# Attention scores in steps of three key tiles over two PSUM buffers

**Trace summary.** One profiled execution on the slowest core, in us unless ns is written; L12 is line 12 of the kernel. 1 busy time (PEld: TensorE's weight loads), 2 busy tenths in 40 slices (PEclk: granted clock), 3 DMA queues, 4 the chain that ended last, 5 costly groups with the idle time before them and its releaser, 6 DMA issues. The chain is left out here.

```text
span 2652.9 us, 38356 instructions
## 1 busy us (share of the span) xinstructions
PE 2370.1 (89%) x15087; PEld 1347.2 (51%) x15087; DVE 1214.8 (46%) x2496; ACT 1557.2 (59%) x2199; POOL 627.0 (24%) x543
## 2 busy tenths in 40 slices
PE   8699999999999999998788659999499889839998
PEld 4333333333333333333777548888245555528997
DVE  5312222222222222223656636655477777565564
ACT  4389999999999999996432125544222222115554
POOL 0000000000000000000133445766244443433443
PEclk9889999999999999998899779999799989959999
DMA  5463333334333334302100125565300000032442
GB/s 197 151 79 48 49 49 48 49 48 49 48 49 49 48 49 48 49 1 93 69 25 24 56 65 144 133 154 117 80 17 17 17 25 24 33 115 70 111 123 37
DMA packets 107284, 176.18 MB, mean 66 GB/s; under 512 B 18776, under 2 KB 80728, under 8 KB 104024
## 3 DMA queue, kind: packets, MB, share of 16 engines
q1 hardware_dynamic: 87064, 145.61, 25.9%
q0 software_dynamic: 19968, 27.96, 6.0%
q10 hardware_dynamic: 64, 0.07, 0.0%
HBM read 123.96 MB, written 49.18 MB: 65 GB/s over the span
## 5 line engine op out<-in xcount | busy, mean ns | idle before, releaser
L592 ACT ACTIVATE att_ring<-att_scores 128x1024 f32<-128x1024 f32 x896 | 864.3, 1037 | 80.5 <-PE att_scores L655 58.9
L655 PE MATMUL att_scores<-att_qs,att_ks 49*128 49x512 f32 (+3 forms) x2304 | 482.0, 450 | 24.9 <-DMA att_ks<-att_one_row 16.5
L655 PEld LDWEIGHTS att_scores<-att_qs,att_ks 49*128 49x128 f32 x2304 | 209.3, 185 | 563.8 <-ACT att_ring L592 431.9
L680 PE MATMUL att_psO<-att_ring,att_vs 128*32 128x512 f32 x3584 | 478.7, 606 | 2.2
L604 DVE TENSOR_TENSOR att_diag<-att_diag,const_tri 128x256 f32<-128x256 f32 x256 | 104.7, 420 | 599.5 <-ACT att_diag L592 599.5
L735 POOL COPY att_vs<-values_vall 128x544 f32<-128x544 f32 x16 | 10.7, 668 | 971.5 <-PE att_psO L680 971.1
L592 ACT ACTIVATE att_diag<-att_scores 128x1024 f32<-128x1024 f32 (+1 forms) x256 | 171.0, 728 | 22.9 <-PE att_psO L680 16.1
L680 PE MATMUL att_psO<-att_diag,att_vs 128*32 128x384 f32 (+3 forms) x1024 | 144.4, 446 | 0.0
L2072 POOL TENSOR_TENSOR lin_spread<-lin_qsT,const_head 128x1024 f32<-128x1024 f32 x64 | 120.2, 1900 | 71.7 <-issue 36.5
L680 PEld LDWEIGHTS att_psO<-att_ring,att_vs 128*32 128x32 f32 x3584 | 71.2, 108 | 127.3 <-issue 95.4
L2384 PE MATMUL lin_psA<-lin_spread,lin_kexp 128*128 128x512 f32 x256 | 131.4, 640 | 4.4 <-POOL lin_spread L2072 1.2
(11 more groups left out here) (362 smaller groups left out, 3578.9 us busy)
## 6 DMA issues: line engine op xcount, KB each, us to landing
att_qs<-qparts_dram SPq DMA_DIRECT2D x90, 256.0 KB, 9.6
att_ks<-kparts_dram SPq DMA_DIRECT2D x90, 256.0 KB, 20.0
experts_w<-L_ffn_w SPq DMA_DIRECT2D x16, 1024.0 KB, 7.2
qparts_dram<-qkv_part SPq DMA_DIRECT2D x16, 512.0 KB, 4.3
kparts_dram<-qkv_part SPq DMA_DIRECT2D x16, 512.0 KB, 5.0
first_o<-L_ffn_Wg SPq DMA_DIRECT2D x16, 512.0 KB, 3.8
first_o<-L_ffn_Wu SPq DMA_DIRECT2D x16, 512.0 KB, 4.8
first_o<-L_ffn_Wd SPq DMA_DIRECT2D x16, 512.0 KB, 6.6
```

The lines of the kernel that those rows point to most:

```text
L592: nc.scalar.activation(dst, flat(scores[step % BUFS])[:, 0:dst.shape[1]], ACT.Exp).then_inc(p_ok, 1)
L655: ins = t.matmul(flat(scores[(NB * h + u) % BUFS])[:, at:at + GW - q0], ks[h % NSTK][half:half + SROWS + 1, kt * P:(kt + 1) * P], qs[h % N ...
L680: ins = t.matmul(psO[n % 2][32 * c:32 * c + 32, GW - p.shape[1]:], vs[h % 2][:, GT * kg + c, :], p, start=m in STARTS and (qb > 0 or c == ...
```

**Starting point.**

| what | value |
|---|---|
| median of three runs | 2651.55 us (2651.52 to 2654.35) |
| profiled execution | 2654.72 us, span 2652.9 us |
| TensorE (PE) busy over the span | 2370.1 us, 89% |
| ScalarE (ACT) busy over the span | 1557.2 us, 59% |
| exponentials of two full tiles | 896, 1037 ns each; 80.5 us idle before them |
| exponentials of diagonals | 256, 728 ns each; 22.9 us idle before them |
| TensorE, ScalarE busy in each 70 us of attention (290 to 1130 us) | 69.5 us, 64 to 64.4 us, at full granted clock |
| one head (the copy of the values by GpSimd, 67.80 us idle and 0.67 us busy) | 68.5 us |

**Computes.**

```python
x = x + attention0(layernorm(x))     # 16 heads of width 16, causal softmax, 4096 tokens of 256
x = x + routed_and_shared_experts(layernorm(x))
x = x + linear_attention(layernorm(x))
x = x + two_of_eight_experts(layernorm(x))

# attention0, the part that the change touches
q = q / math.sqrt(D)
scores = jnp.einsum('bhqd,bhkd->bhqk', q, k)
scores = jnp.where(causal[None, None], scores, jnp.float32(-jnp.inf))
attn = jax.nn.softmax(scores, axis=-1)
out = jnp.einsum('bhqk,bhkd->bhqd', attn, v)
```

**Patch.** A step has three key tiles and there are two buffers of three banks, in place of two tiles and three buffers of two banks; a diagonal's four tiles (1,280 columns) are one step in place of two; a product may stand beside every step in which one is due, where before two steps lay between products as a rule. A head's places in the ring are counted up to a multiple of three.

```diff
-ST = 2
-BUFS = 3
+ST = 3
+BUFS = 2
 RING = 3 * GT
 DIAG_AT = (0, GW, 2 * GW, 2 * GW - P)
 DIAG_W = 2 * GW + 2 * P
-DIAG_TILES = ((0, 1, 3), (2,))
+DIAG_TILES = (0, 1, 3, 2)
...
             if kt == GT - 1:
-                steps += [(qb, 0), (qb, 1)]
-                products.append((len(steps) + 1, qb, qb))
-    steps += [(0, 0), (0, 1)]
-    products.append((len(steps) + 1, 0, 0))
-    return steps, sorted(products, key=lambda m: m[0]), len(full)
+                steps.append((qb,))
+                products.append((len(steps), qb, qb))
+    steps.append((0,))
+    products.append((len(steps), 0, 0))
+    return steps, sorted(products, key=lambda m: m[0]), -(-len(full) // ST) * ST
...
-        if product_due() and (u - at > 1 or ready[0][0] < u - 3):
+        if product_due():
             product()
-            at = u
         elif b is not None and turns[b] < u:
             turn(b)
         while u == last and (ready or turns):
-            product() if ready else turn(turn_due())
+            product() if ready and block_of(ready[0][1]) != (turn_due() or 0) + 2 else turn(turn_due())
...
             def mask(h, u):
 
                 dve.wait_ge(p_ok, NB * h + u + 1)
-                qb, part = STEPS[u]
-                blocks = diag[(QB - 1 - qb) % 2][:, :].rearrange("p (a q) -> p a q", q=P)
-                two = blocks[:, 7:9, :] if part else blocks[:, 0:5:GW // P, :]
-                v.tensor_tensor(two, two, tri.unsqueeze(1).to_broadcast([P, 2, P]), ALU.mult).then_inc(masked, 1)
+                blocks = diag[(QB - 1 - STEPS[u][0]) % 2][:, :].rearrange("p (a q) -> p a q", q=P)
+                for two in (blocks[:, 0:5:GW // P, :], blocks[:, 7:9, :]):
+                    v.tensor_tensor(two, two, tri.unsqueeze(1).to_broadcast([P, 2, P]), ALU.mult).then_inc(masked, 1)
...
                 if is_diag(u):
-                    qb, part = STEPS[u]
-                    parts = [(qb, GT * qb + m, DIAG_AT[m] - 2 * GW * part, P * m) for m in DIAG_TILES[part]]
+                    qb = STEPS[u][0]
+                    parts = [(qb, GT * qb + m, DIAG_AT[m], P * m) for m in DIAG_TILES]
```

More of the change, by code:

```diff
@@ L442, in bounded_schedule @@
     ready = [(NB * (m // NP) + PRODUCTS[m % NP][0], m) for m in range(NP * H)]
-    beside, turns, at = {u: [] for u in range(1, last + 1)}, {}, 0
+    beside, turns = {u: [] for u in range(1, last + 1)}, {}
     for u in range(1, last + 1):
@@ L486, in last_use @@
     order = list(PLACE)
-    uses = [NP * (f // TILES) + MADE_BY[order[f % TILES][0], order[f % TILES][1] // GT] for f in tiles if f >= 0]
+    uses = [NP * (f // TILES) + MADE_BY[order[f % TILES][0], order[f % TILES][1] // GT]
+            for f in tiles if f >= 0 and f % TILES < len(order)]
     return max(uses, default=None)
@@ L525, in attend @@
         scores = [pool.ps(f"scores{r}", [P, ST, GW]) for r in range(BUFS)]
-        psS = [b[:, :, :] for b in scores[0:2]]
-        psM = [scores[2][:, r, :] for r in range(2)]
+        psS = [b[:, 0:2, :] for b in scores]
+        psM = [b[:, 2, :] for b in scores]
         psO = [pool.ps(f"psO{r}", [P, GW]) for r in range(2)]
@@ L573, in region @@
             if is_diag(u):
-                qb, part = STEPS[u]
-                return diag[(QB - 1 - qb) % 2][:, 2 * GW * part:min(2 * GW * (part + 1), DIAG_W)]
+                return diag[(QB - 1 - STEPS[u][0]) % 2][:, :]
             tiles, first = STEPS[u]
```

**Estimate beforehand.** The prediction took TensorE to bound attention after the change. Its terms, +4.4 - 0.5 - 3 = +0.9 us a head, 14 us over 16 heads, gave 2666 us, stated as 2665 us (rounded), range 2637 to 2692.

**After the run.** Run time went up by 2.0%.

The changed kernel took 2705.68 us (2704.47 to 2706.9) against 2651.53 us for the kernel before in the same runs: ratio 1.0202, 95% interval 1.0184 to 1.022, so 54 us or 2% slower.

What follows compares the result with a forecast made beforehand.

Steps and rivals of the forecast that it cites:

- TensorE leads everywhere: Attention steps with a product: TensorE would take 0.66 + 1.00 = 1.66 us against at most 1.36 us on ScalarE.
- Added score time: Score matmuls in attention: 75 pair slots against 56, +19 x 0.23 = 4.4 us a head, as three tiles cost like four.
- Less 3 us of waits that TensorE had before: Attention, mostly a head's four longest query blocks: TensorE's existing waits, about 3 us of 68.5 us a head, would be saved.
- Less 0.5 us where two steps meet and pair up: Score matmuls where two steps meet in a head: their tiles would pair up, taking about 0.5 us off.
- No new waits: TensorE in attention: the per-head total held no term for new waits; only a possible stall at short blocks was mentioned.
- The sum: Attention, per head: +4.4 - 0.5 - 3 = +0.9 us, 14 us over 16 heads, giving 2666 us.
- Two buffers may add a stall at the short blocks: Short query blocks in attention: having two buffers might add a stall, with no size given.
- The other side: Score matmuls: a third tile costing only 0.11 us halves the added time, ending near 2631 us; faster had chance 0.27.
- Fewer exponentials: ScalarE in attention: 46 exponentials a head, down from 72, removing fixed costs, which pays only where ScalarE leads.

**Why the prediction missed.**

The measured time, 2705.68 us, lies above the predicted 2665 us and above its range (2637 to 2692 us); the direction was right, the size was not.

The main cause of the slowdown is the third tile's score matmul. Score tiles run in pairs, one in each half of TensorE's rows; the third of a step has no partner, and the product that follows uses all rows. Three tiles took 0.66 us, as four had before, a single one 0.43 us, as two had, and 37 steps of three in a head make that 16 x 37 = 592 half-empty slots. With half of that one matmul left out (256 of its 512 columns, so that three tiles cost what one and a half pairs cost) the kernel took 2662.35 us, ratio 1.0027 to before in place of 1.0202; when the ring was enlarged as well, the same cut was worth 4.2 us a head, 67 us. The Trainium skill says in "TensorEngine Tiling (Array Packing)", section "Tiling Modes", that tiles operate independently and can execute matmuls in parallel; the trace agrees, with two tiles in 0.43 us, as long as one alone, and four in 0.66 us, and adds that the fuller half sets the end.

The prediction had this cost. The step that failed is its "TensorE leads everywhere": it took off the old waits of TensorE and put the new ones at nothing, and it let steps that meet pair up. Point by point:

- Added score time, +4.4 us a head: right. Cutting the third tile to what pairs would cost took 4.05 us of score time off a head (29.15 to 25.10 us, with the ring of 18 tiles). The sum left out another 0.4 us: 46 steps alone need two fixed parts of 0.20 us more than the 44 score bursts of before.
- Less 3 us of waits that TensorE had before: right in size. Score bursts of the kernel before took about 3.0 us a head above the shortest with the same tiles (four full tiles 0.66 us in one place and 0.96 us in another), and the steps of three that stand alone no longer wait.
- Less 0.5 us where two steps meet and pair up: wrong, it came to +0.3 us. Before, two steps of two ran as one burst of 0.66 us, where one alone took 0.43 us. Now a diagonal and a step of three that met took 1.26 to 1.38 us, against 0.54 and 0.66 us singly. With two buffers the second step's buffer is still being read when its turn comes, so the two don't run as one burst; even with the larger ring such a pair took 1.16 us or more.
- No new waits, since TensorE "leads everywhere": wrong, +1.2 us. They came at two places: 0.7 us where, at the border of two heads, a product stands directly behind a turn and waits for VectorE's reduction, and 0.5 us a head behind products, where a score waits for an exponential that had itself waited, by 1.17 us in one place, for its own place in the ring.
- The sum: with these terms 4.4 + 0.4 - 3.0 + 0.3 + 1.2 = +3.3 us a head, where +3.2 was measured and +0.9 forecast; over 16 heads 52 us and 14 us.
- "Two buffers may add a stall at the short blocks": there were stalls, but they came from the two buffers where steps meet, from the ring and from the schedule, and in long blocks too; a ring of 18 tiles gave back 0.6 us a head (2697.82 us).
- The other side, in which the third tile costs only 0.11 us: ruled out, all bursts of three between products took 0.65 to 0.67 us in two heads.
- Fewer exponentials, whose fixed costs would pay only where ScalarE leads: they paid nothing. ScalarE gave up 37 us of busy time and got 76 us of idle time, and even back to back its steps took as long per column as before.

The change's parts have opposite signs. A product beside any step, with the tiles still in pairs, made the kernel before faster, 2645.38 us, ratio 0.9965; going on from there to steps of three over two buffers, with a diagonal in one step, cost 3.9 us a head. How the waits that are left with the larger ring divide between the two buffers and the order of the schedule was not separated.

**What to carry to other kernels.**

Where matmuls run beside each other in parts of the array, count the columns of the fullest part per burst, not the tiles: an odd number wastes a slot whenever something that takes the whole array stands on either side. Fewer, longer instructions on one engine are worth something only if that engine sets the pace there and if its spacing per column really falls; read the spacing from start to start in a run without gaps, not the length of one. And before waits are booked as saved, go through the new schedule for every buffer's last reader, the ring and the accumulator too: the engine that is to lead has to be shown not to wait.

**What was not expected of the hardware.**

Back to back, ScalarE's exponentials cost by the column alone: 0.909 us for 1,024 columns, 1.365 us for 1,536, 0.89 ns a column in both. The lengths of one (1037 ns and about 1.45 us) hold a fixed part, but the next instruction starts before it is over, so three tiles in one instruction saved nothing in a run without gaps.

A burst's time followed the fuller row half closely: 0.43 us for 512 columns there, 0.54 to 0.55 us for 768 (a diagonal's four tiles, and three tiles with the last one halved), 0.66 us for 1,024, whether these were three tiles or four; a single full tile took 0.43 us, too. That leaves about 0.2 us a burst that do not depend on its columns, between products that split the array by columns. The Trainium skill says in "TensorEngine Tiling (Array Packing)", section "Tiling Modes", that changing the tiling mode drains the TensorE. The trace fits that, with those 0.2 us in every burst, but no run here took a change of mode away by itself.
